# The order of the five engines' work inside one unit of a fused attention kernel

## The edit

Only the order in which each engine issues its work within a slot changes; no operation is added or dropped. TensorE issues the scores of both halves, then both groups of transposes, then the whole side job of slot u (before, these alternated by half, and the side job was split over two slots). ScalarE first takes the side result of slot u-1, then makes both exponentials, then both copies of transposes, then its second part of the side result of slot u-1. VectorE inverts the sums of unit u-1 ahead of the maxima of unit u (before, between the two maxima), and its work on SBUF alone (`apart`, before `between_halves`) comes after the side result.

```diff
--- before.py
+++ after.py
@@ -659,9 +659,11 @@
             for a in range(2):
                 if u < UNITS:
                     scores(pe, u, a)
+            for a in range(2):
                 if 0 <= u - LAG < UNITS:
                     flip(pe, u - LAG, a)
-                side_job(pe, u - 1 + a, 1 - a)
+            for a in range(2):
+                side_job(pe, u, a)
             if u == UNITS + 2:
                 last_project(pe, 1)
         last_flip(pe, 0)
@@ -826,17 +828,17 @@
             if p == 0:
                 split_first_x_hi(act, 1, 2)
         for u in range(END):
-            if u - 2 in SLOT and SLOT[u - 2][0] == "hidden":
-                gate_hi(act, u - 2, *SLOT[u - 2][1:])
-            if u - 2 in SLOT and SLOT[u - 2][0] == "pv":
-                take_o_hi(act, u - 2, SLOT[u - 2][1])
+            scalar_take(act, u - 1)
+            for a in range(2):
+                if u < UNITS:
+                    exponentials(act, u, a)
             for a in range(2):
                 if 0 <= u - LAG < UNITS:
                     evacuate(act, u - LAG, a)
-                if u < UNITS:
-                    exponentials(act, u, a)
-                if a == 0:
-                    scalar_take(act, u - 1)
+            if u - 1 in SLOT and SLOT[u - 1][0] == "hidden":
+                gate_hi(act, u - 1, *SLOT[u - 1][1:])
+            if u - 1 in SLOT and SLOT[u - 1][0] == "pv":
+                take_o_hi(act, u - 1, SLOT[u - 1][1])
             for w in W_HI_AT.get(u, ()):
                 split_w_hi(act, w)
             if u in (FIRST_X1_SLOT - 1, FIRST_X1_SLOT):
@@ -1078,7 +1080,7 @@
                 last_normalise(dve, 1, tt - 1)
         last_normalise(dve, 1, QT - 1)
 
-    def between_halves(dve, u):
+    def apart(dve, u):
 
         if FIRST_X1_SLOT < u <= FIRST_X1_SLOT + KC:
             split_x_lo(dve, u - 1 - FIRST_X1_SLOT)
@@ -1100,15 +1102,14 @@
             take_lo(dve, p, psum[:, 4 + p % 4, :])
         dve.wait_ge(const_ok, 7)
         for u in range(END):
+            if 1 <= u <= UNITS:
+                invert(dve, u - 1)
+                if u % G == 0:
+                    replicate(dve, u // G - 1)
             for a in range(2):
                 if u < UNITS:
                     maximum(dve, u, a)
                 if a == 0:
-                    between_halves(dve, u)
-                    if 1 <= u <= UNITS:
-                        invert(dve, u - 1)
-                        if u % G == 0:
-                            replicate(dve, u // G - 1)
                     if u - 2 in SLOT and SLOT[u - 2][0] == "hidden":
                         gate_lo(dve, u - 2, *SLOT[u - 2][1:])
                     if u - 2 in SLOT and SLOT[u - 2][0] == "pv":
@@ -1118,6 +1119,7 @@
             if 1 <= u <= UNITS and blended_by_vector(u - 1):
                 blend_dve(dve, u - 1)
             vector_take(dve, u - 1)
+            apart(dve, u)
             if u == UNITS + 4:
                 last_normalise(dve, 0, 1)
             for k in range(3 * TERN_CHUNKS):
```

## What the kernel has to compute

```python
B, S, D, H, DH = 2, 1024, 512, 16, 32
q1, k1, q2, k2, v = (heads(x @ w.T) for w in (q1_w, k1_w, q2_w, k2_w, v_w))
attn1 = softmax(einsum('bhqd,bhkd->bhqk', q1, k1) / sqrt(DH))
attn2 = softmax(einsum('bhqd,bhkd->bhqk', q2, k2) / sqrt(DH))
out = einsum('bhqk,bhkd->bhqd', attn1 - lam * attn2, v)      # then heads joined
x = layernorm(x + out @ o_w.T)
g = silu(x @ ternary(w1).T) * (x @ ternary(w3).T)
x = layernorm(x + g @ ternary(w2).T)
```

## The kernel as it stood

| | |
|---|---|
| time, median of 3 runs | 1242.62 us (1242.54 to 1243.68) |
| time of the profiled execution | 1238.71 us |
| its span | 1236.9 us |
| busy: PE, DVE, ACT, POOL | 1180.5, 999.2, 1025.3, 976.7 us |
| granted TensorE clock, mean | 0.994 |
| DVE waits for scores (maximum <- PE) | 136.3 us |
| ACT waits for maxima (exponential <- DVE) | 89.7 us |
| PE matmuls of the scores wait for exponentials | 24.6 us |

### Profiler output for the unedited kernel

One profiled execution on the slowest core, in us unless ns is written; L12 is line 12 of the kernel. 1 busy time (PEld: TensorE's weight loads), 2 busy tenths in 40 slices (PEclk: granted clock), 3 DMA queues, 4 the chain that ended last, 5 costly groups with the idle time before them and its releaser, 6 DMA issues.

```text
span 1236.9 us, 30632 instructions
## 1 busy us (share of the span) xinstructions
PE 1180.5 (95%) x11482; PEld 946.0 (76%) x11482; DVE 999.2 (81%) x1856; ACT 1025.3 (83%) x2010; POOL 976.7 (79%) x651
## 2 busy tenths in 40 slices
PE   8999999899999999889999999999999999999898
PEld 7888878788777778668778778787787787876653
DVE  3668887787999997779889889898898898988643
ACT  4788788868788888889989899899898998999530
POOL 2778788667788889888889888888898898899332
PEclk9999999999999999999999999999999999999999
DMA  7879797965698776873094354441663544321300
GB/s 232 226 212 239 243 280 215 260 173 164 205 295 253 212 232 185 232 195 90 25 209 127 79 129 110 111 120 36 146 153 83 129 102 118 95 74 36 107 1 34
DMA packets 131011, 190.76 MB, mean 154 GB/s; under 512 B 13168, under 2 KB 71792, under 8 KB 130480
## 3 DMA queue, kind: packets, MB, share of 16 engines
q1 hardware_dynamic: 130864, 188.80, 55.8%
HBM read 133.18 MB, written 54.39 MB: 152 GB/s over the span
## 4 chain that ended last, share of the span: by engine, by line
PE 52%; ACT 19%; issue 10%; DVE 10%; DMA 6%; SPq 3%; POOL 0%; ACTq 0%; POOLq 0%; DVEq 0%
PE psum L457 12%; PE psum L472 11%; ACT e L689 9%; PE psum L485 9%; PE psum L517 5%; ACT mixT L697 5%; DVE nmax L865 5%; PE psum L567 4%; DMA q_raw<-in_wff 3%; PE psum L633 3%; PE psum L542 3%; PE psum L644 2%; DMA w_ternary<-q_tern 1%; SPq L1265 1%; PE psum L554 1%
## 5 line engine op out<-in xcount | busy, mean ns | idle before, releaser
L865 DVE TENSOR_REDUCE nmax<-psum 128x1 f32<-128x1024 f32 x512 | 623.9, 1219 | 138.5 <-PE psum L472 136.3
L689 ACT ACTIVATE e<-psum,nmax 128x1024 f32<-128x1024 f32 x512 | 582.9, 1139 | 94.3 <-DVE nmax L865 89.7
L1142 POOL TENSOR_TENSOR e<-e 128x1024 f32<-128x1024 f32 x254 | 603.5, 2376 | 21.2
L1139 POOL TENSOR_SCALAR e<-e,coef 128x1024 f32<-128x1024 f32 x254 | 284.5, 1120 | 155.0 <-DVE coef L876 151.7
L472 PE MATMUL psum<-k_st,q_st 96*128 96x512 f32 x1024 | 361.4, 434 | 27.8 <-ACT e L689 24.6
L697 ACT ACTIVATE mixT<-psum 128x512 f32<-128x512 f32 x512 | 319.4, 624 | 39.3 <-PE psum L485 36.3
L485 PEld LDWEIGHTS psum<-ident,e 128*128 128x128 f32 x2048 | 256.5, 140 | 70.8 <-issue 2.3
L485 PE MATMUL psum<-ident,e 128*128 128x128 f32 x2048 | 307.9, 272 | 2.0 <-ACT mixT L697 2.0
L472 PEld LDWEIGHTS psum<-k_st,q_st 96*128 96x128 f32 x1024 | 170.9, 192 | 72.4 <-ACT e L689 32.8
L517 PE MATMUL psum<-mixT,v_st 128*32 128x128 f32 x4096 | 138.1, 276 | 0.0
L517 PEld LDWEIGHTS psum<-mixT,v_st 128*32 128x32 f32 x4096 | 104.1, 109 | 21.5 <-issue 17.6
(11 more groups left out here) (117 smaller groups left out, 1269.7 us busy)
## 6 DMA issues: line engine op xcount, KB each, us to landing
k_st<-qk_parts SPq DMA_DIRECT2D x189, 256.0 KB, 5.1
q_st<-qk_parts SPq DMA_DIRECT2D x189, 128.0 KB, 3.1
q_raw<-in_wff SPq DMA_DIRECT2D x48, 352.0 KB, 6.0
qk_parts<-p_out_lo SPq DMA_DIRECT2D x64, 256.0 KB, 2.8
qk_parts<-p_out_hi SPq DMA_DIRECT2D x64, 256.0 KB, 3.8
p_w_raw<-in_w SPq DMA_DIRECT2D x40, 256.0 KB, 5.1
v_st<-v_rows SPq DMA_DIRECT2D x16, 512.0 KB, 6.1
w_ternary<-q_tern SPq DMA_DIRECT2D x24, 176.0 KB, 5.5
```

Source lines behind the costliest of these rows:

```text
L689: nc.scalar.activation(e[:, n % E_RING, a, :], score_bank[a].rearrange("p b k -> p (b k)"), ACT.Exp, bias=nmax[:, a, n % 2:n % 2 + 1], acc ...
L865: nc.vector.tensor_reduce(nmax[:, a, n % 2:n % 2 + 1], score_bank[a], axis=AX.XY, op=ALU.max, negate=True).then_inc(maxed[a], 1)
L1139: nc.gpsimd.tensor_scalar(e[:, n % E_RING, 1, :], e[:, n % E_RING, 1, :], coef[:, n % SUMS:n % SUMS + 1], 1.0, ALU.mult, ALU.mult).then_in ...
L1142: nc.gpsimd.tensor_tensor(e[:, n % E_RING, 0, :], e[:, n % E_RING, 0, :], e[:, n % E_RING, 1, :], ALU.add).then_inc(blended_pool, 1)
```

## Forecast, written ahead of the run

TensorE was taken to bound the slots before (97.8 of 100 us busy), at 4.26 us per unit; a new VectorE-ScalarE loop makes it 4.66, 0.40 more times 256, about 102 us: 1345 us, range 1295 to 1400.

## On the chip

New time over old: 1.0431, so slower.

| | before | after |
|---|---|---|
| time, median of 4 runs each | 1242.58 us | 1297.1 us (1294.56 to 1298.41) |
| ratio | | 1.0431, 95% interval 1.0405 to 1.0457 |
| time and span of the profiled execution | 1238.71 and 1236.9 us | 1294.56 and 1292.7 us |
| DVE waits for scores (maximum <- PE) | 136.3 us | 59.5 us |
| ACT waits for maxima (exponential <- DVE) | 89.7 us | 172.2 us |

What follows compares the result with a forecast made beforehand.

Steps and rivals of the forecast that it cites:

- The ring through the inversion: VectorE and ScalarE, per unit: inversion, both maxima, second exponential, next inversion run one after another; 4.11 us, about 4.55 with additions.
- 0.3 us for hand-overs and averaged side work: Estimated addition to the closed loop through VectorE and ScalarE, on top of the summed durations, giving about 4.55 us.
- ScalarE's limit of 4.9 us in hidden slots: ScalarE, hidden slots: two exponentials, two copies, gate copy and tanh before the next first exponential; 2 x 1.36 + 2 x 0.62 + about 0.95.
- The average of 4.66 us per unit, 0.40 us more than before, 102 us in all: All slots: average time per unit after the change, its growth times 256 units, all on the path that sets the end.
- The base of 4.26 us: Slots of the kernel before: about 1090 us for 256 units, 4.26 us each, bounded by TensorE.
- the second wrong step: Projection slots: VectorE's SBUF-only work stands ahead of the next inversion and does not always fit into the exponential wait.
- the way to a gain that ends at 1225 us: Opposite case: overlapping maxima keep the loop under TensorE's work, undivided side jobs remove most TensorE waits; about 1225 us; faster 0.03.
- That the change removes no work and can gain only where TensorE waits: Whole kernel: the change only reorders, so gains at most the few per cent in which TensorE waits.

## Review

### Why the prediction was right in direction and too high in size

The forecast was 1345 us, 102 us more than before, with a range of 1295 to 1400 us. Measured were 1297.1 us, 54.5 us more: the way was right, and the time lies inside the range by 2 us.

**The main cause** of the measured loss (1242.6 to 1297.1 us) is that the new order closes rings of waits that are nearly equally long, 4.29, 4.14 and 4.08 us in a hidden slot (one in which TensorE makes a hidden part of the feed-forward block), where three of the six such slots of a tile took 3.7 to 3.8 us before. The first one, across VectorE and ScalarE, sets most slots of the changed kernel: the inversion of one unit waits for the second exponential of that unit and stands ahead of both maxima of the next, whose second one leads to the next second exponential. In the changed kernel the inversion waits 147.7 us for exponentials (0.4 us before). Adding 0.26 us ahead of the inversion made nine of the twelve slots of a tile 0.21 to 0.28 us longer each, so the ring binds there. But it is not the whole price: with the inversion moved a unit later, which opens this ring, the kernel took 1278.25 us, and only with the side job of TensorE split over two slots again as well 1248.89 us. The second ring, which lies beneath the first, is: low part of a side result (VectorE's difference to ScalarE's rounded copy, the gate copy), whole side job, next scores, first maximum, low part. The third shows in the chain of waits when both others are open: second exponential, two copies of transposes, gate copy, low part, second maximum, second exponential; no run opened it then. How much splitting the side job gives while the inversion still stands ahead was not tried, so how the loss divides is known only in this order: of the 56 us lost behind unit 96 about 17 us go with the first ring and 27 us with the second, and 12 us remain.

**The ring through the inversion** was named ahead and is there, step by step, in the chain of waits. Its size was overestimated: about 4.55 us, and more with a gate's low part, were predicted; 4.29 us were measured with that part in it. The sum took whole durations, 4.53 us with the low part, and added 0.3 us for hand-overs and averaged side work, a term that no run shows by itself. In the trace of the changed kernel the ring from start to start is 0.27 us (inversion to first maximum), 1.13 us (to the low part), 0.33 us (to the second maximum), 1.25 us (to the exponential) and 1.31 us (to the next inversion), hand-overs included. The first maximum is listed with 1.21 us; the exponential with its accumulator read takes 1.21 us from start to end (798.76 to 799.97), not 1.36 us, and the inversion starts 0.10 us after it. The Trainium skill, page "Perfetto Trace Analysis", section "Optimizing Scalar/DVE Operations", says that part of an instruction's profiled latency overlaps with the next instruction. The trace agrees: the overlap is 0.08 us at each maximum.

**ScalarE's limit of 4.9 us in hidden slots** (two exponentials, two copies, gate copy and tanh in a row) failed in the same way and did not bind: in one such slot of the changed kernel, from 794.47 to 798.76 us, ScalarE has 0.26 us of waiting for a maximum in 4.29 us, so its own work there is about 4.0 us. The two copies take 1.08 us together, where twice the mean before was 1.25 us.

**The average of 4.66 us per unit, 0.40 us more than before, 102 us in all**, is the mis-sized term, and two steps behind it were wrong. The base of 4.26 us was: it came from slots said to run from about 60 us on, over about 1090 us, but in the kernel before the inversions of units 0 and 255 start at 37.6 and 1157.4 us, 4.39 us per unit. The changed kernel takes 4.62 us per unit, near the 4.66, so the growth is 0.23 and not 0.40 us. That this level was met is luck, for it is the mean of 4.89 us in the first 96 units and 4.46 us behind them, and the second wrong step put the projection slots, which fill most of the first 96, among those that grow. They did not: these units take 469.0 us after and 467.5 us before. The inversion waits for exponentials there too (28.5 us in 39 units, against 119.2 us in 135 units behind), but the slots were already longer on average than the ring of 4.3 us; what sets them was not tested. The loss is 0.36 us for each of the 159 units behind, 56.5 us, of which almost none shows in the slots with down and output products (13.9 and 14.0 us per tile).

**What was missed** are the second and the third ring. The prediction treated the undivided side job as a help at most, as the way to a gain that ends at 1225 us. With the first ring open, it cost a further 29 us (1278.25 us with whole side jobs, 1248.89 us with split ones). The way from ScalarE's copies and gate copy over the low part on VectorE to the second maximum was not named.

**That the change removes no work and can gain only where TensorE waits** held: the instructions are 30632 both times, and TensorE's busy share from 600 to 700 us fell from 97.8 to 92.4%.

### What to carry to other kernels

When work is reordered on several in-order engines, draw for each slot the rings that lead from one instruction over the waits back to the same instruction of the next slot; a small operation that waits for the end of a ring and stands at its beginning (here 0.27 us of inversion) couples everything between. Sum such a ring from start to start as the trace shows neighbours, not from listed durations. Engine orders belong together: in the changed kernel putting back the inversion alone gave 1373 us and TensorE's order alone 1502 us, both worse than either complete order, so a part undone by itself need not tell what that part costs. Loading a ring tells whether it binds; opening it gives back only what stands above the next ring (here 4.29 against 4.14 us).

### What the runs showed of the hardware

Four one-column reciprocals in a row on VectorE, listed with 0.147 us each, delay what follows by 0.26 us together, 0.065 us each. Two neighbouring copies of 128x512 from PSUM on ScalarE take 1.08 us in the changed kernel: the second starts 0.48 us after the first, though each is listed with 0.59 us.
